# Two expert layers with routing in between: where the routing reads its logits, how its maps are compared, and who adds the output

**Trace summary.** One profiled execution on the slowest core, in us unless ns is written; L12 is line 12 of the kernel. 1 busy time (PEld: TensorE's weight loads), 2 busy tenths in 40 slices (PEclk: granted clock), 3 DMA queues, 4 the chain that ended last, 5 costly groups with the idle time before them and its releaser, 6 DMA issues.

```text
span 326.7 us, 9276 instructions
## 1 busy us (share of the span) xinstructions
PE 292.3 (89%) x3427; PEld 237.4 (73%) x3427; DVE 194.4 (59%) x596; ACT 139.5 (43%) x321; POOL 139.0 (43%) x159
## 2 busy tenths in 40 slices
PE   7799998989979899999989999998689999999920
PEld 2785565765479899999867777764348999999920
DVE  6993474675635344442546888776847555555516
ACT  3222535626356566667243345340024454445500
POOL 4772100050563544322132566764054676665320
PEclk9999999997999999999999999999989999999975
DMA  7735998020379656610300000000038776677127
GB/s 190 166 106 158 417 404 323 3 96 2 108 212 294 218 163 192 183 63 25 99 0 2 14 14 14 15 21 28 1 104 275 222 210 182 194 210 193 45 77 248
DMA packets 23752, 44.87 MB, mean 137 GB/s; under 512 B 5044, under 2 KB 14392, under 8 KB 23720
## 3 DMA queue, kind: packets, MB, share of 16 engines
q1 hardware_dynamic: 16632, 34.42, 32.9%
q0 software_dynamic: 4160, 7.72, 8.8%
q10 hardware_dynamic: 2928, 2.29, 2.4%
HBM read 37.73 MB, written 6.69 MB: 136 GB/s over the span
## 4 chain that ended last, share of the span: by engine, by line
PE 64%; DVE 19%; DMA 10%; issue 3%; ACT 1%; POOL 1%; DVEq 1%; ACTq 0%; SPq 0%; POOLq 0%
PE ps L704 59%; PE ps L707 4%; DMA y_rows<-ys,did 3%; DMA xg<-xn_rows,gid 2%; DMA w2a<-y_rows 2%; DMA w_space<-in_w1a 2%; DMA w2a<-in_low 2%; DVE w_space L2005 1%; DVE stats L1639 1%; DVE ohr L1815 1%; DVE w2b L1546 1%; DVE w_space L1559 1%; DVE w2a L1553 1%; DVE w_space L2002 1%; DVE mv L1641 1%
## 5 line engine op out<-in xcount | busy, mean ns | idle before, releaser
L704 PE MATMUL ps<-xgT,w_space 64*128 64x128 f32 x1092 | 70.1, 276 | 2.9 <-DMA w_space<-in_w1a 1.8
L704 PEld LDWEIGHTS ps<-xgT,w_space 64*128 64x128 f32 x1092 | 65.6, 188 | 6.7 <-issue 4.2
L704 PE MATMUL ps<-w_space,hT 64*128 64x192 f32 x728 | 68.0, 328 | 1.0 <-DVE ys L1913 1.0
L704 PEld LDWEIGHTS ps<-w_space,hT 64*128 64x128 f32 x728 | 59.4, 188 | 1.3 <-issue 1.1
L636 POOL DMA_INDIRECT y_rows<-ys,did x36 | 36.3, 1009 | 53.0 <-DVE ys L1913 53.0
L627 POOL DMA_INDIRECT xg<-xn_rows,gid x38 | 36.9, 971 | 39.6 <-DVE did L1842 25.1
L704 PE MATMUL ps<-ones 128*128 128x512 bf16 x151 | 39.8, 410 | 1.2 <-DVE ones L1530 1.2
L603 POOL TENSOR_TENSOR rstd<-var_eps,mhalf 128x1 f32<-128x1 f32 (+1 forms) x28 | 16.6, 594 | 49.4 <-DVE var_eps L1645 49.2
L1896 DVE COPY xgT<-ps 128x256 f32<-128x256 f32 x38 | 16.1, 424 | 31.7 <-PE ps L707 27.2
L1414 ACT ACTIVATE w_space<-w2b 128x768 f32 x23 | 19.4, 843 | 28.0 <-PE ps L704 19.6
L1401 ACT ACTIVATE hT<-ps,b1a 128x128 f32<-128x128 f32 x90 | 24.8, 375 | 11.8 <-PE ps L704 11.7
(11 more groups left out here) (232 smaller groups left out, 462.3 us busy)
## 6 DMA issues: line engine op xcount, KB each, us to landing
w_space<-in_w1b SPq DMA_DIRECT2D x23, 384.0 KB
w_space<-in_w1a SPq DMA_DIRECT2D x15, 576.0 KB, 4.3
w2a<-in_w2a SPq DMA_DIRECT2D x8, 576.0 KB, 7.3
w2b<-in_w2b SPq DMA_DIRECT2D x8, 384.0 KB, 12.7
xn_rows<-xn SPq DMA_DIRECT2D x16, 96.0 KB, 1.6
region<-bn_rows ACTq DMA_DIRECT2D x2, 384.0 KB, 4.3
b2a<-in_b2a SPq DMA_DIRECT2D x1, 768.0 KB, 14.4
y_rows<-ys SPq DMA_DIRECT2D x1, 768.0 KB, 12.1
```

What stands on the lines that cost most here:

```text
L704: return nc.tensor.matmul(o, l, r, start=start, stop=stop)
```

**Starting point.**

| | before |
| --- | --- |
| median of 3 runs (lowest to highest) | 326.06 us (325.95 to 327.91) |
| the profiled execution, its span | 328.64 us, 326.7 us |
| mean granted clock of TensorE | 0.971 |
| busy share of PE, DVE, ACT, POOL | 89%, 59%, 43%, 43% |
| chain that ended last: PE, DVE, DMA | 64%, 19%, 10% |
| second routing, the three map operations of DVE (L1805, L1808, L1810) | 0.54 us each |
| end: 16 additions of DVE, first start to last start | 318.96 to 324.28 us |

**Reference program.**

```python
h = tok(x)                                  # three levels of patches, joined and projected
h = h + attn0(layernorm(h))
h = h + ffn0(layernorm(h))                  # top-1 of 8 experts, F = 768, gelu
h = h + attn1(layernorm(h))                 # linear attention with decay, layernorm of its output
h = h + ffn1(layernorm(h))                  # top-2 of 8 experts, F = 512, silu
...
logits = flat @ router_w.T                  # ffn1
probs = softmax(logits)
topk_probs, topk_idx = top_k(probs, 2)
importance = probs.sum(axis=0)              # a weight for each expert from all tokens
balanced = topk_probs / (1 + 0.1 * (importance - 1) + 0.01)[topk_idx]
balanced = balanced / balanced.sum(-1)
out = sum over the two experts of balanced * expert(flat)
```

**Patch.**

`route` works in 16-bit numbers: copies of the constants (`iota16`, `J16`, `tok16`) are made once early in the kernel, slots are copied to `slot16`, and the two remaining maps and the one-hot rows are written from 16-bit operands, with the tokens of four tiles side by side. The third map (which slots are taken) is dropped; the row number in a tile is stored plus 128, so that zero means free. `texpi` comes after `gid`. The second routing reads the logits of the residual rows (`H_all`) rather than those of the normalised rows (`xn_all`); the last tile's statistics move into `route`, and the shift for the softmax is taken later. GpSimd takes its square roots in another order. At the end VectorE adds the even tiles, TensorE the odd ones as products with diagonal matrices of the weights (`diag`), which ScalarE copies to `H`. In the embedding, both products of 64 columns come before both of 16, and the filling products between are 10 instead of 16 in the first routing and 26 more before the end.

```diff
-        AB = hT[:, 0].rearrange("p c n -> p (c n)")[:, 0:2 * T * 3 * NT1 // 2].bitcast(BF16).rearrange("p (i a j) -> p i a j", i=2 * T, a=3)
+        AB_all = hT[:, 0].rearrange("p c n -> p (c n)")[:, 0:2 * T * 3 * NT1 // 2].bitcast(BF16)
+        iota16 = sb("iota16", [P, P, 4], BF16)
+        J16 = sb("J16", [P, NT1, 2 * T], BF16)
...
-        ohr = ohr_all[:, :].bitcast(BF16).rearrange("p (i n) -> p i n", n=P)
+        ohr = ohr_all[:, :].bitcast(BF16).rearrange("p (q n i) -> p q n i", n=P, i=4)
+
+        def maps(k):
+
+            n, nt = T * (k + 1), (NT0, NT1)[k]
+            return AB_all[:, 0:3 * n * nt].rearrange("p (a j i) -> p a j i", a=3, j=nt)
...
+        diag = dec[:, 0:T, :].rearrange("p (k u) n -> p k u n", k=2)
...
-            for t in (0, 4):
-                sp.wait_ge(final, t + 2)
+            for t in range(0, T - 2, 2):
+                sp.wait_ge(final, t // 2 + 1)
+                sp.wait_ge(h_copied, T // 2 + t // 2 + 1)
                 sp.dma_start(rows_of_two(out, t), H[:, t:t + 2, :]).then_inc(stored, 16)
...
             def norm_out(t):
 
-                root(4, t, 1, t + 1)
                 pool.wait_ge(rstd_ready[4], t + 1)
...
-                if t >= 1:
+                if 1 <= t < T:
                     root(3, t - 1, 1, t)
...
                 if t >= 1:
+                    root(4, t - 1, 1, t)
+                if 1 <= t < T - 1:
                     norm_out(t - 1)
+                if t == T - 1:
+                    root(3, T - 1, 1, T)
+                    norm_out(t - 1)
+            norm_out(T - 1)
             mlp(1)
...
-                filler(16, 7)
+                filler((10, 16)[k], 7)
...
-                    last = mm(bank(6, P, 3 * nt), ohr[:, i, :], AB[:, i, :, 0:nt], i == 0, i == n - 1)
+                    last = mm(bank(6, P, 2 * nt), ohr[:, i // 4, :, i % 4],
+                              maps(k)[:, 0:2, :, i].rearrange("p a j -> p (a j)"), i == 0, i == n - 1)
...
             mlp(1)
+
+            for u in range(HALF):
+                mm(bank(u, P, D), ident, H[:, 2 * u + 1, :], True, False)
+            pe.wait_ge(ffn[1]["y"], NT1 - 1)
+            filler(26, 6)
+            for u in range(HALF):
+                pe.wait_ge(back[1][2 * u], 16)
+                mm(bank(u, P, D), diag[:, 0, u, :], back1[:, 0, 2 * u + 1, :], False, False)
+                pe.wait_ge(back2[2 * u], 16)
+                mm(bank(u, P, D), diag[:, 1, u, :], back1[:, 1, 2 * u + 1, :], False, True).then_inc(pe_h, 1)
...
-            act.wait_ge(final, 4)
-            act.dma_start(rows_of_two(out, 2), H[:, 2:4, :]).then_inc(stored2, 16)
-            act.wait_ge(final, T)
+            for u in range(HALF):
+                act.wait_ge(pe_h, T // 2 + u + 1)
+                act.activation(H[:, 2 * u + 1, :], bank(u, P, D), ACT.Copy).then_inc(h_copied, 1)
+            act.wait_ge(h_copied, T // 2 + HALF)
             act.dma_start(rows_of(out, T - 1), H[:, T - 1, :]).then_inc(stored2, 16)
...
-                else:
-                    dve.wait_ge(xn_last, T - 1)
-                src = bank(2, P, T * E).rearrange("p (t e) -> p t e", t=T) if k == 0 else xn_all[:, :, D:XW]
+                src = bank(2, P, T * E).rearrange("p (t e) -> p t e", t=T) if k == 0 else H_all[:, :, D:XW]
...
+                    norm_stats(4, H[:, T - 1, :], T - 1)
+                    norm_var(4, T - 1)
+                else:
+                    v.tensor_tensor(lg[:], src, spread(sm[:, 1, :], 2, [P, T, E]), ALU.subtract).then_inc(shift_ready, 1)
...
-                did_(v.tensor_tensor(AB[:, 0:n, 2, 0:nt], spread(cst[:, C_J:C_J + nt], 1, [P, n, nt]),
-                                     spread(slot[:, 2, 0:n], 2, [P, n, nt]), ALU.is_equal))
...
+                did_(v.tensor_copy(slot16[:, :, 0:n], slot[:, 1:3, 0:n]))
+                settle()
+                AB = maps(k)
+                did_(v.tensor_tensor(AB[:, 2], J16[:, 0:nt, 0:n], spread(slot16[:, 1, 0:n], 1, [P, nt, n]), ALU.is_equal))
+                settle()
+                did_(v.tensor_tensor(AB[:, 0], AB[:, 2], spread(tok16[:, 0:n], 1, [P, nt, n]), ALU.mult))
+                did_(v.tensor_scalar(AB[:, 1], AB[:, 2], cst[:, C_TOK + 2 * T:C_TOK + 2 * T + 1], None, ALU.mult))
                 settle()
 
                 for i in range(0, n, 4):
-                    v.tensor_tensor(ohr[:, i:i + 4, :], spread(cst[:, C_IOTA:C_IOTA + P], 1, [P, 4, P]),
-                                    spread(slot[:, 1, i:i + 4], 2, [P, 4, P]), ALU.is_equal).then_inc(ohr_ready, 1)
-                did_(v.tensor_tensor(jmap[:, 0:nt, :],
...
+                    v.tensor_tensor(ohr[:, i // 4], iota16[:, :, :], spread(slot16[:, 0, i:i + 4], 1, [P, P, 4]), ALU.is_equal
+                                    ).then_inc(ohr_ready, 1)
+                if k == 1:
+                    dve.wait_ge(xn_last, T)
+                    did_(v.tensor_reduce(sm[:, 1, :], xn_all[:, :, D:XW], AX, ALU.max))
+                    settle()
+                    v.tensor_tensor(lg[:], xn_all[:, :, D:XW], spread(sm[:, 1, :], 2, [P, T, E]), ALU.subtract
+                                    ).then_inc(shift_ready, 1)
+                else:
+                    texp_early()
                 dve.wait_ge(inv_done, k + 1)
...
                     v.tensor_scalar(gid[k][:, 0:nt], gid[k][:, 0:nt], ROWS - 1, None, ALU.bitwise_and
                                     ).then_inc(map_ready, 1)
+                    texp_early()
+                did_(v.tensor_reduce(texp[:, 0:nt], jmap[:, 0:nt, :], AX, ALU.add))
+                settle()
+                v.tensor_copy(texpi[k][:, 0:nt], texp[:, 0:nt]).then_inc(texp_ready, 1)
...
+                    if k == 1 and s <= 2:
+                        v.tensor_tensor(diag[:, s - 1], spread(ident, 1, [P, HALF, P]), spread(pmax[:, s - 1, 1:T:2], 2, [P, HALF, P]), ALU.mult)
...
-            for t in range(T + 1):
...
+            for t in range(0, T, 2):
+                dve.wait_ge(back[1][t], 16)
+                did_(v.scalar_tensor_tensor(H[:, t, :], back1[:, 0, t, :], pmax[:, 0, t:t + 1], H[:, t, :], ALU.mult, ALU.add))
+                settle()
+                dve.wait_ge(back2[t], 16)
+                v.scalar_tensor_tensor(H[:, t, :], back1[:, 1, t, :], pmax[:, 1, t:t + 1], H[:, t, :], ALU.mult, ALU.add
+                                       ).then_inc(final, 1)
```

More of the change, by code:

```diff
@@ L62 @@
 WB = 4
-SPACE = 7424
+SPACE = 6912
 D2 = D // 3
@@ L122, in constants @@
         c[:, C_TOK + k * T:C_TOK + (k + 1) * T] = (k * ROWS + row[None, :]) // P
-        c[:, C_TOK + (2 + k) * T:C_TOK + (3 + k) * T] = p[:, None]
+        c[:, C_TOK + (2 + k) * T:C_TOK + (3 + k) * T] = P + p[:, None]
     c[:, C_ROW:C_ROW + NT1] = 2 * ROWS + np.arange(NT1) * P + p[:, None]
@@ L232, in build @@
         t0 = first(48, 2 * 512)
-        t1 = first(DH, 512)
-        t2 = first(DH, 512)
         w0t = first(48, EMBED)
@@ L286, in build @@
         ys = sb("ys", [P, 2, D])
+        t1, t2 = (hT[0:DH, u].rearrange("p c n -> p (c n)")[:, 0:512] for u in range(2))
         short = hT[0:DH].rearrange("p u c n -> p u (c n)")[:, :, 0:4 * P]
-        AB = hT[:, 0].rearrange("p c n -> p (c n)")[:, 0:2 * T * 3 * NT1 // 2].bitcast(BF16).rearrange("p (i a j) -> p i a j", i=2 * T, a=3)
+        AB_all = hT[:, 0].rearrange("p c n -> p (c n)")[:, 0:2 * T * 3 * NT1 // 2].bitcast(BF16)
+        iota16 = sb("iota16", [P, P, 4], BF16)
+        J16 = sb("J16", [P, NT1, 2 * T], BF16)
+        tok16 = sb("tok16", [P, 2 * T], BF16)
+        slot16 = sb("slot16", [P, 2, 2 * T], BF16)
         jmap = hT[:, 1].rearrange("p c n -> p (c n)")[:, 0:NT1 * (E - 1)].rearrange("p (j e) -> p j e", j=NT1)
         ohr_all = sb("ohr", [P, T * P])
-        ohr = ohr_all[:, :].bitcast(BF16).rearrange("p (i n) -> p i n", n=P)
+        ohr = ohr_all[:, :].bitcast(BF16).rearrange("p (q n i) -> p q n i", n=P, i=4)
+        def maps(k):
+            n, nt = T * (k + 1), (NT0, NT1)[k]
+            return AB_all[:, 0:3 * n * nt].rearrange("p (a j i) -> p a j i", a=3, j=nt)
         wqk2 = sb("wqk2", [P, 3, W_END + E])
@@ L579, in _ @@
                         sp.dma_start(dst[:, 0, t:t + 2, :], rows_of_two(y_rows[k], t)).then_inc(back[k][t], 16)
-            for t in (0, 4):
-                sp.wait_ge(final, t + 2)
+            for t in range(0, T - 2, 2):
+                sp.wait_ge(final, t // 2 + 1)
+                sp.wait_ge(h_copied, T // 2 + t // 2 + 1)
                 sp.dma_start(rows_of_two(out, t), H[:, t:t + 2, :]).then_inc(stored, 16)
-            sp.wait_ge(final, T - 1)
+            sp.wait_ge(final, HALF)
             sp.dma_start(rows_of(out, T - 2), H[:, T - 2, :]).then_inc(stored, 16)
-            sp.wait_ge(stored, 16 * 3)
+            sp.wait_ge(stored, 16 * 4)
         @block.gpsimd
@@ L668, in norm_out @@
             def norm_out(t):
-                root(4, t, 1, t + 1)
                 pool.wait_ge(rstd_ready[4], t + 1)
-                n = XW if t < T - 1 else D
```

(70 more changed lines are left out.)

**After the run.** The kernel now needs 1.6% less time.

| | before | after |
| --- | --- | --- |
| median (lowest to highest) | 326.99 us (325.95 to 331.08, 4 runs) | 321.61 us (321.09 to 321.86, 4 runs) |
| ratio, 95% interval | | 0.9839 (0.9803 to 0.9876) |
| the profiled execution, its span | 328.64 us, 326.7 us | 321.86 us, 320.0 us |
| mean granted clock of TensorE | 0.971 | 0.995 |
| chain that ended last: PE, DVE, DMA | 64%, 19%, 10% | 70%, 14%, 8% |

The ratio leaves out one disturbed run of before (331.08 us). The changed kernel is 1.6% faster, about 5.2 us.

The account below looks back on a forecast made before the run. TensorE was taken to set the time except at the two routings and the end, where the chain of waits leaves its expert loops. Gains of 3.6 + 0.3 + 0.3 = 4.2 us led from 326.06 to 321.9 us, range 319.5 to 324.8.

Parts of the forecast that it names:

- Second routing: Expert choice before the second layer: starts right after the last residual addition, counting gains at most 1.8 us; 3.6 us together.
- The comparisons: Second routing, VectorE: four comparisons fall from 2.50 us to an estimated 1.3 with 16-bit operands, a gain of 1.2.
- The maps with their extra copy: Second routing: maps of 3 x 0.54 us, made in 16 bits, give perhaps 0.3 us after an extra copy.
- moving the expert numbers: Second routing: putting the expert numbers behind the row list gives another 0.3 us.
- late weights: Strongest way to slower, with slow 16-bit patterns and strided loads: expert numbers delay weights, ending near 328 us; slower, chance 0.05.
- First routing: Before the first layer: gather about 0.6 us forward, but the chain hangs on the weights until 94.83; 0.3 us counted.
- End: Kernel's end: VectorE drops from 16 additions to 8, but the chain waits for the reads until 323.11; 0.3 us.
- Elsewhere TensorE sets the time and nothing changes: Everything outside the two routings and the end: TensorE is the limit there, so no change in time.

**Why the prediction was right, and where its sum was not.**

The forecast was 321.9 us, with 319.5 to 324.8; the changed kernel took 321.61 us, at 0.9839 (0.9803 to 0.9876) of the time before. The number and the direction held. The forecast added up 3.6 us from the second routing, 0.3 from the first and 0.3 from the end, and took all else as unchanged. That last step failed, and that the sum still came out is in part luck.

The main cause of the measured outcome is a second routing that brings its layer forward by 2.9 us (from the start of the filling products ahead of it to the issue of the reads at the end, 94.15 us before and 91.24 after), and next to it a stretch of the embedding that is 1.75 us shorter. With 32-bit operands put back alone the kernel took 324.06 us, 0.9913 of before, and its trace has the two routings longer by 2.2 us. With the normalised logits put back alone it took 323.32 us, 0.9892 of before. With only the order of the embedding's products changed (equal shapes together), on the kernel before, it took 325.51 us, 0.9949 of before.

- **Second routing: 3.6 us forecast; the mechanism held, at 3.4 us to its first gather.** VectorE's choices were to come 2.7 us earlier, of which only 1.8 would reach the counting, because TensorE's 28 filling products end no sooner. Counted from the start of the fill, the choices came 2.6 us earlier and the counts were used after 6.63 us instead of 8.64, 2.0 earlier. With four filling products fewer, the wait between choices and counts fell from 1.23 to 0.65 us, so the fill was the limit (though that trace gained nothing by the end of the layer, with TensorE's clock at 0.50 in the layer's first products). The 2.6 us have two sources: GpSimd's order of roots brought the end of the last addition 0.84 us closer to the start of the fill, and the residual logits cut 1.75 us between that addition and the choices. The comparisons went from 2.50 to 1.43 us, 1.1 against 1.2 forecast. The maps with their extra copy went from 1.61 to 1.21 us, 0.4 against 0.3. The 0.3 for moving the expert numbers (which expert's weights each tile takes) behind the row list was not there: from the last comparison to the gather it took 2.11 us before and takes 2.06, as the softmax shift went into the place and TensorE's products ended later than both.
- **What was given back: 0.5 us, from the expert numbers.** The forecast had late weights only as its way to a slower kernel. On a small scale they were late: the weights are now issued 0.75 us after the first gather instead of 0.56 ahead of it, and the gather takes 4.00 us instead of 3.54. With the numbers put ahead again the gather took 3.49 us and the layer's first product came 0.46 us sooner after the counts. The net of the second routing is 2.9 us, not 3.6.
- **First routing: 0.6 us forecast to the gather, 0.61 measured (8.24 to 7.63 us).** Half of it was written off to the weights, on which the chain was to hang. In two traces with this routing, taken with other parts of the change undone or altered, the chain hung there and 0.3 to 0.8 us reached the layer. In the profiled execution of the changed kernel nothing did: the granted clock fell to 0.50 during the filling products behind the routing, which took 6.39 us instead of 4.71, and the layer waited for TensorE.
- **End: 0.3 us forecast, not resolved.** With the old end put back the kernel took 322.16 us (0.9808 to 0.9904 of before), and the end took 10.7 to 11.1 us in three traces with the old end and 10.3 to 11.3 in five with the new. The reads still end last, as forecast.
- **The step that failed: "Elsewhere TensorE sets the time and nothing changes".** TensorE sets the time in the embedding too, and the change acts there. The products of the joined projection took 3.64 us where products of 64 and of 16 columns took turns, and 1.89 where equal shapes come together. The Trainium skill's page "TensorEngine Tiling (Array Packing)", section "Key Properties", says that a change of tiling mode drains TensorE; this trace fits that, with 0.28 to 0.32 us idle before each group of another shape.

In the profiled executions the terms that the traces show are 1.75 us in the embedding and 2.9 in the second routing, 4.7 us in all; with the 0.3 to 0.8 that the first routing gave in other traces it would be 5.0 to 5.5. The ratio stands for 5.2 us (1.6% of 327), its interval for 4.1 to 6.4. The forecast summed to 4.2 and landed within 0.3 us of the measured time although it lacked a term of 1.75 us: the second routing was counted 0.7 us too high, and the median from which it started, 326.06 us, lay 0.7 below that of the later executions.

The granted clock (0.971 before, 0.995 after, as means) doesn't explain the gain. With the old end put back the mean was 0.979 and the time the same within its interval; most of the difference lies in the end, where TensorE was idle before. In the expert loops, where TensorE sets the time, most tiles take 4.01 us in the first layer and 2.7 to 2.9 us in the second, in both traces. Around the first routing's logits the clock was at 0.50 for some 3 us in the kernel before; the last products ahead of the logits took 0.2 us longer for it and the step from the choices to the counts 0.09 (0.75 against 0.66).

**What to carry to other kernels.**

Group products of one shape: count how often TensorE changes shape on the critical stretch, not how many products there are. When an engine is made ready sooner, look at what the next engine has queued until then; a fill of fixed length is a wait of fixed length, and before it is cut, look at the granted clock of the products behind it. When a list is moved ahead of another, ask which transfer each one releases and in which order they will now be issued.

**What the runs showed of the hardware.**

- A group of 64-column or of 16-column products cost TensorE 0.42 to 0.47 us, with one product in it or with two that read different halves of the rows.
- VectorE's comparison of 512 elements took 0.625 us with 32-bit inputs and a 16-bit output (2.50 for four), and 0.36 with all three in 16 bits (1.43 for four), with the slots broadcast over the middle dimension and four adjacent elements inside. The Trainium skill's page "VectorE: DVE Perf Modes", section "The perf-mode tier table (the rule you actually need)", gives tensor_tensor twice the rate for bf16 in SBUF; the rows go the same way, with 1.75 times per instruction.
- One gather of 128 rows in the second layer took 3.2 to 3.5 us where a weight transfer was issued 0.56 us ahead of it, in three traces, and 4.0 to 4.3 where it was issued 0.75 us behind, in five. In the first layer it took 4.0 us with the weights 0.04 to 0.05 us ahead, in two traces, and 4.5 to 4.7 with them 0.6 behind, in three. Why the order matters was not tried further.
- The 21 filling products of 512 columns took 4.71 us at the full granted clock and 6.39 where it stood at 0.50, the lower level, for about 3.4 us of them.
